# Reordering ScalarE's slot, splitting the incoming statistics, and moving the sta_lo subtractions from VectorE to GpSimd

**Trace summary.** The page is one execution under the profiler, slowest core; times in us unless marked ns, Lnnn a source line. Parts: engine busy times, 40 slices in busy tenths (PEclk is TensorE's granted clock), DMA queues, the critical chain, the costliest instruction groups (busy, mean ns, idle before and its releaser), DMA issues.

```text
span 838.8 us, 11770 instructions
## 1 busy us (share of the span) xinstructions
PE 765.8 (91%) x3712; PEld 622.2 (74%) x3712; DVE 629.3 (75%) x1348; ACT 515.1 (61%) x1273; POOL 503.1 (60%) x388
## 2 busy tenths in 40 slices
PE   4958789899999999989899999989989999999997
PEld 3756578677777788867687788768777778888775
DVE  5858567869989677677888866778888867767774
ACT  6744655666694666657767555566668466565562
POOL 0006368751626888773363678876163678888886
PEclk9979999999999999999999999999999999999999
DMA  8982000004442260001543442000444220000001
GB/s 331 363 315 76 1 0 1 1 1 159 172 147 101 101 225 1 2 1 52 202 148 121 156 141 86 2 1 1 151 152 175 101 101 25 2 1 1 1 0 51
DMA packets 34254, 76.91 MB, mean 92 GB/s; under 512 B 1296, under 2 KB 17680, under 8 KB 34192
## 3 DMA queue, kind: packets, MB, share of 16 engines
q1 hardware_dynamic: 34192, 76.16, 25.5%
HBM read 71.96 MB, written 4.19 MB: 91 GB/s over the span
## 4 chain that ended last, share of the span: by engine, by line
PE 52%; DVE 26%; ACT 11%; issue 8%; POOL 2%; DMA 1%; ACTq 0%; DVEq 0%; POOLq 0%
PE gram L367 20%; PE ysum L389 17%; DVE ew L472 7%; PE ysum L398 7%; PE stage L414 6%; DVE sta_lo L604 4%; PE stage L416 3%; ACT mov_hi L640 3%; ACT val L658 3%; DVE mov_lo L481 3%; DVE bn L489 3%; ACT squares L724 2%; POOL mov_lo L762 2%; ACT yt L694 1%; DVE pair L503 1%
## 5 line engine op out<-in xcount | busy, mean ns | idle before, releaser
L762 POOL TENSOR_TENSOR mov_lo<-ew,mov_hi 128x512 fp32r<-128x512 f32 x384 | 502.9, 1335 | 327.9 <-ACT mov_hi L640 267.3
L640 ACT ACTIVATE mov_hi<-ew 128x512 fp32r<-128x512 f32 x384 | 228.9, 629 | 263.2 <-DVE ew L472 205.2
L472 DVE SCALAR_TENSOR_TENSOR ew<-gram,rnorm,adjt_sb 128x512 f32<-128x512 f32 x384 | 267.5, 742 | 91.5 <-PE gram L367 79.5
L389 PE MATMUL ysum<-mov_hi,sta_hi 128*128 128x512 f32 x512 | 176.0, 414 | 29.1 <-ACT yt L694 22.0
L389 PE MATMUL ysum<-mov_hi,sta_lo 128*128 128x512 f32 x512 | 165.4, 394 | 0.0
L398 PE MATMUL ysum<-mov_lo,sta_hi 128*128 128x512 f32 x512 | 158.2, 391 | 2.1 <-POOL mov_lo L762 1.4
L389 PEld LDWEIGHTS ysum<-mov_hi,sta_hi 128*128 128x128 f32 x512 | 91.2, 190 | 58.5 <-issue 38.7
L367 PE MATMUL gram<-ht_hi,ht_lo 128*128 128x512 f32 x384 | 127.2, 403 | 4.1 <-DVE ew L472 3.8
L367 PE MATMUL gram<-ht_lo,ht_hi 128*128 128x512 f32 x384 | 128.9, 397 | 0.0
L367 PE MATMUL gram<-ht_hi 128*128 128x512 f32 x384 | 124.7, 396 | 0.0
L398 PEld LDWEIGHTS ysum<-mov_lo,sta_hi 128*128 128x128 f32 x512 | 95.7, 188 | 26.1 <-POOL mov_lo L762 3.1
(11 more groups left out here) (43 smaller groups left out, 621.5 us busy)
## 6 DMA issues: line engine op xcount, KB each, us to landing
adj_sb<-in_adj SPq DMA_DIRECT2D x32, 1024.0 KB, 5.0
adjt_sb<-in_adj_t SPq DMA_DIRECT2D x32, 1024.0 KB, 4.8
x_sb<-in_x SPq DMA_DIRECT2D x8, 512.0 KB, 6.6
out<-x_sb SPq DMA_DIRECT2D x8, 512.0 KB, 3.2
cst<-in_consts SPq DMA_DIRECT2D x1, 640.0 KB, 5.0
```

The source lines that it names most:

```text
L389: mm = nc.tensor.matmul(ysum[:, part], sta[:, q * P:(q + 1) * P], mov_hi[:, s % RING_HI, part], start=(q == 0 and sta is hi), stop=False)
L472: nc.vector.scalar_tensor_tensor(out=ew[:, c % RING_EW, cols], in0=gram[:, c % 2, cols], scalar=rnorm[plan.cos_index[f, g] % 4][:, q:q + 1 ...
L640: nc.scalar.activation(mov_hi[:, s % RING_HI, cols], ew[:, c % RING_EW, cols], ACT.Copy)\
L762: nc.gpsimd.tensor_tensor(mov_lo[:, s % RING_LO, cols], ew[:, c % RING_EW, cols], mov_hi[:, s % RING_HI, cols].bitcast(F32), ALU.subtract)\
```

**Starting point.**

- median of 3 runs: 841.12 us (837.56 to 841.33)
- the profiled execution: 840.54 us, span 838.8 us
- TensorE (PE) busy: 765.8 us, 91%
- VectorE (DVE) busy: 629.3 us, 75%
- ScalarE (ACT) busy: 515.1 us, 61%
- GpSimd (POOL) busy: 503.1 us, 60%

**Task.**

```python
h = jnp.maximum(_layernorm(x, axis=-1), 0.0)
x = x + relu(concat([h, einsum('bid,bij->bjd', h, adj) / degree]) @ W.T + b)
h = jnp.maximum(_layernorm(x, axis=-1), 0.0)
for i in range(3):                        # x = x + the result
    h = h @ W_i + b_i
    nh = h / jnp.maximum(norm(h), 1e-12)
    ew = adj * einsum('bij,bkj->bik', nh, nh)
    h = einsum('bpq,bqc->bpc', ew, h)
    if i < 2: h = relu(h)
```

**Change tried.** ScalarE's slot begins with the copy of ysum to yt, where one is due, and then makes mov_hi. The statistics of the incoming x are made in two halves, the first two ticks earlier (a neighbour sum's slot is one tick, a convolution's two). The sta_lo subtractions are done by GpSimd, behind its mov_lo of the slot.

```diff
--- before.py
+++ after.py
@@ -57,6 +57,8 @@
 
     def later(self, s, ticks):
         want = self.tick(s) + ticks
+        while self.tick(s) > want:
+            s -= 1
         while self.tick(s) < want:
             s += 1
         return s
@@ -71,7 +73,8 @@
         s = free
         while self.tick(s) > self.tick(free) - 4:
             s -= 1
-        self.put("E_bn", g, s)
+        self.put("E_bn", g, self.later(s, -2))
+        self.put("E_bn2", g, s)
         self.put("E_root", g, self.later(s, 2))
         self.put("E_nrm", g, self.later(s, 3))
         self.put("E_h", g, self.later(s, 4))
@@ -481,19 +484,21 @@
                 nc.vector.tensor_tensor(mov_lo[:, s % RING_LO, :], adj_tile(s),
                                         mov_hi[:, s % RING_HI, :].bitcast(F32), ALU.subtract).then_inc(lo_dve, 1)
 
-            def statistics(i, n, src, ready, at_least):
-
-                for h, ts, _ in HALVES:
-                    dve.wait_ge(ready[h], at_least)
-                    for t in range(NT)[ts]:
-                        b = nc.vector.bn_stats(bn6[i][:, t, :], src[:, t, :])
+            def statistics(i, n, h, src, ready, at_least):
+
+                ts = HALVES[h][1]
+                dve.wait_ge(ready[h], at_least)
+                for t in range(NT)[ts]:
+                    b = nc.vector.bn_stats(bn6[i][:, t, :], src[:, t, :])
                 b.then_inc(bn_done[i], 1)
-                dve.wait_ge(bn_done[i], n + 1)
-                for t in range(NT):
+                dve.wait_ge(bn_done[i], 2 * n + h + 1)
+                for t in range(NT)[ts]:
                     m = nc.vector.bn_aggr(mean[i][:, t, 0:2], bn6[i][:, t, :])
                 m.then_inc(mean_done[i], 1)
-                dve.wait_ge(mean_done[i], n + 1)
-                nc.vector.tensor_reduce(var[i][:, :], mean[i][:, :, 1:3], AX, ALU.add).then_inc(var_done[i], 1)
+                if h == 1:
+                    dve.wait_ge(mean_done[i], 2 * n + 2)
+                    nc.vector.tensor_reduce(var[i][:, :], mean[i][:, :, 1:3], AX, ALU.add)\
+                        .then_inc(var_done[i], 1)
 
             def inverse_root(i, n, to):
 
@@ -555,7 +560,8 @@
                             out=x1_sb[g % 4][:, ts, :], in0=stage[:, ts, :], scalar=0.0,
                             in1=x_sb[g % 2][:, ts, :], op0=ALU.max, op1=ALU.add).then_inc(stage_read[h], 1)
                 for g in plan.due("B_bn", s):
-                    statistics(1, plan.nth("B_bn", g), x1_sb[g % 4], stage_read, stage_nth["B_z", g] + 1)
+                    for h in range(2):
+                        statistics(1, plan.nth("B_bn", g), h, x1_sb[g % 4], stage_read, stage_nth["B_z", g] + 1)
                 for g in plan.due("B_nrm", s):
                     if plan.nth("B_nrm", g) > 0:
                         dve.wait_ge(second_h[1], plan.nth("B_nrm", g))
@@ -596,17 +602,9 @@
                     i, n = norm_of(f, g)
                     inverse_root(2 + i, n, rnorm[plan.cos_index[f, g] % 4])
 
-                for f, g in plan.due("sta_lo", s):
-                    p = plan.pos[f, g]
-                    src = val[norm_of(f, g)[0]] if f else h_sb
-                    for h, ts, cols in HALVES:
-                        dve.wait_ge(sta_hi_done[h], plan.nth("sta_hi", (f, g)) + 1)
-                        nc.vector.tensor_tensor(tiles(sta_lo[p % 2][:, cols]), src[:, ts, :],
-                                                tiles(sta_hi[p % 2][:, cols]).bitcast(F32), ALU.subtract)\
-                            .then_inc(sta_lo_done[h], 1)
-                for g in plan.due("E_bn", s):
-                    n = plan.nth("E_bn", g)
-                    statistics(0, n, x_sb[g % 2], [x_in[g % 2]] * 2, 16 * (g // 2 + 1))
+                for h, step in enumerate(["E_bn", "E_bn2"]):
+                    for g in plan.due(step, s):
+                        statistics(0, plan.nth(step, g), h, x_sb[g % 2], [x_in[g % 2]] * 2, 16 * (g // 2 + 1))
                 for g in plan.due("E_nrm", s):
                     n = plan.nth("E_nrm", g)
                     if n > 0:
@@ -679,9 +677,6 @@
                 return stage_nth[{0: ("B_z", g), 1: ("H", (2, g)), 2: ("H", (3, g)), 3: ("O_out", g)}[f]]
 
             for s in range(plan.first, plan.end):
-                if 0 <= s + HI_AHEAD < SLOTS:
-                    high_part(s + HI_AHEAD)
-
                 for f, g in plan.due("y", s):
                     p = plan.pos[f, g]
                     if p > 0:
@@ -693,6 +688,9 @@
                             act.wait_ge(item_done, NT * (p + 1))
                         nc.scalar.activation(yt[:, cols], ysum[:, cols], ACT.Relu if f in (1, 2) else ACT.Copy)\
                             .then_inc(y_read[h], 1)
+                if 0 <= s + HI_AHEAD < SLOTS:
+                    high_part(s + HI_AHEAD)
+
                 for g in plan.due("B_root", s):
                     half_root(1, plan.nth("B_bn", g))
                 for g in plan.due("B_h", s):
@@ -766,6 +764,14 @@
             for s in range(plan.first, plan.end):
                 if 0 <= s + LO_AHEAD < SLOTS and not lo_on_dve(s + LO_AHEAD):
                     low_part(s + LO_AHEAD)
+                for f, g in plan.due("sta_lo", s):
+                    p = plan.pos[f, g]
+                    src = val[norm_of(f, g)[0]] if f else h_sb
+                    for h, ts, cols in HALVES:
+                        pool.wait_ge(sta_hi_done[h], plan.nth("sta_hi", (f, g)) + 1)
+                        nc.gpsimd.tensor_tensor(tiles(sta_lo[p % 2][:, cols]), src[:, ts, :],
+                                                tiles(sta_hi[p % 2][:, cols]).bitcast(F32), ALU.subtract)\
+                            .then_inc(sta_lo_done[h], 1)
 def kernel(x, adj, L0_gnn_W, L0_gnn_b, L1_gnn_W0, L1_gnn_b0, L1_gnn_W1, L1_gnn_b1, L1_gnn_W2, L1_gnn_b2):
     import numpy as np
     import concourse.bacc as bacc
```

**Forecast.** The prediction saw no single bound, with the chain of waits 52% TensorE and 26% VectorE. Its terms, -14, -15, -3, +6 and +3 us, summed to -23 us, giving 818 us, range 798 to 842.

**After the run.** The edit saved 3.6% of the run time.

The changed kernel takes 811.4 us (median of 4 runs, 811.01 to 811.68) against 841.23 us; the ratio is 0.9642, interval [0.9622, 0.9662], that is 29.8 us faster. The profiled execution has a span of 809.4 us. TensorE is now busy 752.9 us (93%), VectorE 564.1 us (70%), ScalarE 509.6 us (63%) and GpSimd 578.3 us (71%).

The account below looks back on a forecast made before the run.

Parts of the forecast that it names:

- sta_lo step: VectorE loses 64 subtractions, some 33 us of them on the chain; other VectorE work fills part: -15 us.
- +3 us at the start: At the start the first convolutions get their sta_lo only just ahead of use: +3 us.
- yt step: At phase changes, yt no longer stands behind two mov_hi copies; most of TensorE's 22.0 us wait goes: -14 us.
- statistics step: On VectorE, the statistics stand in the way as two shorter blocks: -3 us.
- GpSimd's price: GpSimd takes 64 subtractions, 83 us in all, nearly full in the pure convolution stretch; late low parts cost +6 us.
- feared other side: GpSimd falls a slot behind per convolution phase, TensorE waits about 1.5 us in 24 phases: 850 us; slower given 0.15.

**Why the prediction was right on the total and wrong on its parts.**

The forecast was 818 us with a range of 798 to 842, and 811.4 us was measured: the direction and the range held. The sum behind it, -23 us against -29.8 us, was made of terms that were off in both directions, so that it came this near was in part luck.

**The main cause.** Moving the sta_lo subtractions from VectorE to GpSimd is what made the kernel faster: alone it gave 24.0 us (842.0 to 818.0 us), and left out of the full change it costs 21.3 us (832.7 beside 811.4 us). What counted was the time that they held VectorE's list of work. With the subtractions on GpSimd, and VectorE given the same wait and other work in their old place, about as long as they had taken there on average, the kernel took 836.2 us, and of the 29.8 us gained 6.8 us were left. That run had one fall of the TensorE clock between 100 us and the last product, so hardly any of this loss is the clock's.

**The sta_lo step was mis-sized.** The move was priced from the share of the chain: sta_lo held 4%, some 33 us, half of which would be filled by other VectorE work, so -15 us, and with +6 us for late low parts and +3 us at the start a net of -6 us. The runs showed -24.0 us net. Two things were missed. First, the subtractions set off more than their own time. The kernel before at a change of phase where TensorE stood still, from (2,2) to (2,3), and in the 4 us behind it (columns: bounds, length, busy us (instructions) of TensorE, weight load, VectorE, ScalarE, GpSimd, clock, DMA share, GB/s):

```profile
361.00:365.00 4.00, 1.14 (x5) 0.55 (x4) 3.45 (x14) 2.55 (x6) 2.78 (x3) 1.00 0.00 0
365.00:369.00 4.00, 4.00 (x15) 3.40 (x15) 3.04 (x7) 2.65 (x7) 3.21 (x3) 0.58 0.00 0
```

Here TensorE stood idle for most of 4 us, because yt, ScalarE's copy of the finished sum, was late, and right after it the granted clock was 0.58 of full on average over 4 us, in which TensorE, busy throughout, got through 15 matmuls. Behind the same change in the kernel after:

```profile
352.00:356.00 4.00, 4.00 (x23) 3.18 (x22) 3.27 (x8) 3.04 (x7) 4.00 (x4) 1.00 0.01 2
```

TensorE gets through 23 matmuls in 4 us, at full clock (the mix of wide and narrow products isn't quite the same). Between 100 us and the last product the clock fell to its lower level (1.2 GHz) six times before, three times with the move alone, and not at all after the full change. What a fall cost is read from like phases ((f,g) is convolution f of graph g). In the kernel before, (2,1) and (2,3), with one, took 30.53 and 30.25 us, (2,5), without, 29.27 us; with the move alone, (3,0) and (3,2), with one, took 28.31 and 28.35 us, (3,4), without, 27.51 us. So a fall cost 0.8 to 1.3 us, and six of them 5 to 8 us. That is an estimate; no run changed the clock alone.

Second, the sta_lo on VectorE was long because GpSimd was running. Its 64 subtractions took 67.9 us there, while the shortest kind took 0.69 us, 44 us for 64; the other 24 us came on top. The 37 that began while GpSimd had no subtraction under way took 0.68 to 0.69 us, the 27 others 1.32 to 1.79 us. The Trainium skill, page "SBUF — State Buffer", section "Who interferes with whom", says that a VectorE instruction with two inputs in SBUF contends with a GpSimd instruction that reads SBUF, and that one with a single SBUF input, outside of VectorE's two-port modes, does not. The traces agree: 0.69 or up to 1.79 us for the same subtraction, whereas 128-element statistics with one input, put in the subtractions' old place on VectorE, took 271 to 296 ns in all 192 instances, 171 of which began while GpSimd was at work.

**The yt step was too large.** It was put at -14 us of the 22.0 us that TensorE waited for yt. With ScalarE's order changed alone the wait fell to 4.9 us as foreseen, but the kernel gained 9.7 us, and some 4 to 6 us of that may be clock by the estimate above, as it fell once between 100 us and the last product instead of six times. The wait was in good part a consequence: mov_hi, ScalarE's rounded copy of ew in front of yt, was waiting for a late ew, VectorE's product. Copying yt in time leaves ew late, and TensorE's gram matmuls then waited 10.4 us for it instead of 3.8 us. With the sta_lo subtractions moved and ScalarE's order untouched, the same wait for yt already fell to 12.1 us.

**The statistics step** of -3 us, for making the statistics of the incoming x in two shorter blocks, was not borne out: alone, the split gave 1.3 us with an interval that includes no change, and it moved the lateness into the phase before. The gains of the three parts alone add up to 9.7 + 1.3 + 24.0 = 35.0 us, against 29.8 us of all together. The excess is about as large as the noise of such a sum; that two of the parts cure in part the same stall is seen in the wait for yt, which fell with either.

**GpSimd's price** of +6 us for late low parts was not seen. TensorE's waits for GpSimd's mov_lo went from 1.4 to 0.5 us at the matmul and from 3.1 to 4.5 us at the weight load. ScalarE and VectorE waited more for it (6.9 and 6.1 us, against 2.0 us and none). The +3 us at the start was right: the first convolution phase grew from 39.65 to 42.19 us in the full change, and to 41.64 us with the move alone.

**The feared other side**, GpSimd 94% full and a slot behind in each phase, did not come as a loss. In the pure stretch GpSimd was 93.15% busy, near the 94% foreseen, and TensorE 100%. GpSimd did fall behind at times: after the two subtractions at 346.35 us it ran eight of mov_lo without a pause, until 358.90 us. The slack was there: mov_lo is wanted later than mov_hi. Such runs are not free of risk for VectorE, though: with 1.3 us of extra work a phase on VectorE's list, one tiny operation twice waited 4.20 us while GpSimd was in one.

TensorE's busy time also understated what there was to gain. The Trainium skill, page "Trainium Kernel Development and Optimization", section "Performance Expectations", warns that matmul busy time is a bad measure of how near a kernel is to its best, because matmuls are pipelined. The trace agrees: for the same cycle of eight phases, with 928 weight loads, TensorE was 94.5% busy before and 97.2% after, 2.8% more, but it did the work in 190.7 us instead of 200.9 us, 5.4% faster.

**What to carry to other kernels.**

An engine that is 75% busy can still set the time, if its list is static and its side work falls into the slots just ahead of a hand-over: price side work by the wait that it starts downstream (here ew, mov_hi, yt, TensorE and then the clock), not by its share of the chain. When several cures aim at one stall, run each alone and one left out; moving an operation of the late engine to one with room was worth 24 us, making the victim go first 9.7 us, and cutting its statistics in two next to nothing. When one engine's two-input operations run beside GpSimd, count them at their disturbed length.

**What the runs showed of the hardware.**

- A VectorE operation with two inputs in SBUF mostly waits for the end of one GpSimd instruction, but it may wait out several. The 128x8 `pair` took 167 ns at best. In the eight profiled kernels 210 of its instances took over 175 ns, and 208 of them ended 0.02 to 0.03 us after the GpSimd subtraction that was under way when they began; these took up to 1305 ns. The other two, in the run with 1.3 us a phase of extra statistics on VectorE, took 4203 and 4201 ns: GpSimd ran mov_lo subtractions of 1.3 us back to back, and they waited for the rest of one and three more, the last of the run. The Trainium skill, page "SBUF — State Buffer", section "SBUF: two separate sides", has the loser blocked while the other's instruction holds the shared port pair. The 208 agree with one such instruction, the two do not, and there the measurement decides. Back-to-back instructions alone don't make the difference, as in the kernel after `pair` got in after one of them:

```profile
354.34 0.85 DVE L508 SCALAR_TENSOR_TENSOR pair<-rec,var 128x8 f32<-128x8 f32 x1
```

```profile
348.85 10.05 POOL L760 TENSOR_TENSOR mov_lo<-ew,mov_hi 128x512 fp32r<-128x512 f32 x8
```

What made the two wait longer stays open.

Rows of `pair` in the kernel before and in the run with those extra statistics (min/median/max ns):

```profile
L503 DVE SCALAR_TENSOR_TENSOR pair<-rec,var x40: 167/574/1250, 7.5 to 804.1; 128x8 f32<-128x8 f32 x40
```

```profile
L510 DVE SCALAR_TENSOR_TENSOR pair<-rec,var x40: 167/568/4203, 7.7 to 797.6; 128x8 f32<-128x8 f32 x40
```

- Pauses of TensorE of 2.3 to 2.9 us were followed by a stretch at the lower clock in six cases after 100 us of the kernel before, but not in two others, after 2.87 us at 562 us there and after 3.27 us at 109 us of the kernel after. With the statistics split alone, three pauses of 1.8 to 1.9 us were followed by one too. So the length of the pause alone does not tell whether the clock falls. The kernel after has no pause over 1.3 us from 113 us to the last product, and ran at clock 1.00 from 100 to 800 us.
